# Projections of a fused attention and expert layer in five matmuls instead of six, with the work of a head pair in another order

## The edit

The 192 channels are cut in 128 and 64 instead of 96 and 96. The first 128 keep three products. The last 64 stand twice in one tile (high part in the upper 64 partitions, low part in the lower 64) against weights that stand twice too, so that two matmuls cover them: five in all. The token tiles `xa` and `xs` are double-buffered, `oT` gets a seventh slot. In a pass, q and k are both projected between the first and the second group of transposes; the third tile of scores moves behind the third group; all work for other batches stands between the second and the third group, with token transposes in pair 2, one token tile of values in each of pairs 3 to 5, and the output projection in pairs 0 (two tiles) and 1 (one). ScalarE and VectorE follow the same order. The diff, cut; ScalarE's extra work moves as VectorE's does, and the ring's list follows it.

```diff
-        xnb = sb(at, "xnb", [P, MT, D])
-        xb = [sb(at, f"xb{s}", [KH, 2, SEQ], F32R) for s in range(2)]
+        xnb = sb(at, "xnb", [P, MT, 2 * P])
+        xa = [[sb(at, f"xa{i}{s}", [P, SEQ], F32R) for s in range(2)] for i in range(2)]
+        xs = [sb(at, f"xs{i}", [P, SEQ], F32R) for i in range(2)]
...
-        wq = [sb(at, f"wq{s}", [KH, 2, 3 * DI], F32R) for s in range(2)]
-        v = [sb(at, f"v{i}", [P, MT, DI]) for i in range(2)]
-        oT = sb(at, "oT", [P, NPAIR, SEQ])
...
-            def split_product(o, lhsT, rhs, kts):
-                steps_ = [(kt, a, c) for kt in range(kts) for a, c in PARTS]
-                for i, (kt, a, c) in enumerate(steps_):
-                    last = pe.matmul(o, lhsT(kt, a), rhs(kt, c), start=i == 0, stop=i == len(steps_) - 1)
-                return last
+            def terms(b, cols):
+                hi, lo, both_ = xa[b % 2][0], xa[b % 2][1], xs[b % 2]
+                return ((hi, wq[0][:, 0, cols]), (hi, wq[1][:, 0, cols]), (lo, wq[0][:, 0, cols]),
+                        (both_, wq[0][:, 1, cols]), (both_, wq[1][:, 1, cols]))
...
-                        last = pe.transpose(o[0:KH, m * P:(m + 1) * P], xnb[:, m, kt * KH:(kt + 1) * KH], ident[:])
+                        last = pe.transpose(o[:, m * P:(m + 1) * P], xnb[:, m, kt * P:(kt + 1) * P], ident[:])
...
-                o = place("values", b, m, half)
-                c0 = 2 * DI + half * 384
-                last = split_product(o[:, 0:384], lambda kt, a: xb[a][:, kt, m * P:(m + 1) * P],
-                                     lambda kt, c: wq[c][:, kt, c0:c0 + 384], 2)
-                done(last, "values", b, m, half)
+                for half in range(2):
+                    o = place("values", b, m, half)
+                    c0 = 2 * DI + half * 384
+                    for i, (x_, w_) in enumerate(terms(b, slice(c0, c0 + 384))):
+                        last = pe.matmul(o[:, 0:384], x_[:, m * P:(m + 1) * P], w_, start=i == 0, stop=i == 4)
+                    done(last, "values", b, m, half)
...
-                last = split_product(o[:, 0:SEQ], lambda kt, a: wq[a][:, kt, c0:c0 + P],
-                                     lambda kt, c: xb[c][:, kt, :], 2)
+                for i, (x_, w_) in enumerate(terms(s // NPAIR, slice(c0, c0 + P))):
+                    last = pe.matmul(o[:, 0:SEQ], w_, x_[:], start=i == 0, stop=i == 4)
...
-                        last = pe.matmul(o[:, 0:D], oT[:, p, m * P:(m + 1) * P], wot[:, p, :], start=p == 0, stop=p == NPAIR - 1)
+                        last = pe.matmul(o[:, 0:D], oT[:, (b * NPAIR + p) % OSLOTS, m * P:(m + 1) * P], wot[:, p, :], start=p == 0, stop=p == NPAIR - 1)
...
@@ -708,33 +715,34 @@
                     if scored:
                         score(s + 1, 0)
                         score(s + 1, 1)
+                    transpose_probs(s, 0)
                     if ahead:
                         project("q", s + 2)
-                    transpose_probs(s, 0)
-                    if ahead:
                         project("k", s + 2)
                     transpose_probs(s, 1)
-                    if scored:
-                        score(s + 1, 2)
 
                     if p == 0 and route:
-                        project_out(b - 1)
+                        project_out(b - 1, (0, 1))
+                    if p == 1 and route:
+                        project_out(b - 1, (2,))
+                    if p == 2 and more:
+                        transpose_tokens(b + 1)
+                    if p >= 3 and more:
+                        values(b + 1, p - 3)
                     if p == 3 and route:
                         route_transpose(b - 1)
                     if p == 4 and route:
                         route_logits(b - 1)
                     if p == 5 and route:
                         route_rank(b - 1)
-                    if p == 3 and more:
-                        transpose_tokens(b + 1)
-                    if p >= 4 and more:
-                        for i in range(3 * p - 12, 3 * p - 9):
-                            values(b + 1, i // 2, i % 2)
+
                     transpose_probs(s, 2)
+                    if scored:
+                        score(s + 1, 2)
                     spread_sums(s)
                     apply_probs(s)
...
-                    act.activation(xb[0][:, kt, :], bank[6 + j][0:KH, 0:SEQ], ACT.Copy).then_inc(x_hi[j], 1)
+                    act.activation(xs[b % 2][:] if kt else xa[b % 2][0][:], bank[6 + j][:, 0:SEQ], ACT.Copy).then_inc(x_hi[j], 1)
...
                     scored, ahead, more, route = s + 1 < NPAIRS, s + 2 < NPAIRS, b + 1 < B, b > 0
                     if scored:
                         exp(s + 1, 0)
+                    transposed(s, 0)
+                    if scored:
                         exp(s + 1, 1)
                     if ahead:
                         projected("q", s + 2)
-                    transposed(s, 0)
-                    if ahead:
                         projected("k", s + 2)
                     transposed(s, 1)
...
                     transposed(s, 2)
+                    if scored:
+                        exp(s + 1, 2)
                     sums_spread(s)
...
-                    last = dve.tensor_scalar(xnb[:, m, :], h[:, t, :], mv[:, t, 0:1], rstd[:, t:t + 1], ALU.subtract, ALU.mult)
+                    dve.tensor_scalar(xnb[:, m, 0:P], h[:, t, 0:P], mv[:, t, 0:1], rstd[:, t:t + 1], ALU.subtract, ALU.mult)
+                    last = dve.tensor_scalar(xnb[:, m, P:2 * P].rearrange("p (a d) -> p a d", a=2),
+                                             h[:, t, P:D].rearrange("p (o d) -> p o d", o=1).broadcast_to([P, 2, D - P]),
+                                             mv[:, t, 0:1], rstd[:, t:t + 1], ALU.subtract, ALU.mult)
...
-                    dve.tensor_tensor(xb[1][:, kt, :], bank[6 + j][0:KH, 0:SEQ], xb[0][:, kt, :].bitcast(F32), ALU.subtract).then_inc(x_free[j], 1)
+                    if kt == 0:
+                        dve.tensor_tensor(xa[b % 2][1][:], bank[6 + j][:, 0:SEQ], xa[b % 2][0][:].bitcast(F32), ALU.subtract).then_inc(x_free[j], 1)
+                    else:
+                        low = slice(D - P, P)
+                        dve.tensor_tensor(xs[b % 2][low, :], bank[6 + j][low, 0:SEQ], xs[b % 2][low, :].bitcast(F32), ALU.subtract).then_inc(x_free[j], 1)
...
-                dve.tensor_tensor(oT[:, s % NPAIR, :], bank[6 + j][:, 0:SEQ], rrow[s % 2][:], ALU.mult).then_inc(x_free[j], 1)
+                dve.tensor_tensor(oT[:, s % OSLOTS, :], bank[6 + j][:, 0:SEQ], rrow[s % 2][:], ALU.mult).then_inc(x_free[j], 1)
...
                     if scored:
                         row_max(s + 1, 0)
                         row_max(s + 1, 1)
+                    transposed(s, 0)
                     if ahead:
                         projected("q", s + 2)
-                    transposed(s, 0)
-                    if ahead:
                         projected("k", s + 2)
                     transposed(s, 1)
...
-                    if scored:
-                        row_max(s + 1, 2)
 
                     if p == 0 and route:
-                        output(b - 1)
+                        output(b - 1, (0, 1))
+                    if p == 1 and route:
+                        output(b - 1, (2,))
                         route_norm(b - 1)
+                    if p == 1 and more:
+                        normalised(b + 1)
+                    if p == 2 and more:
+                        tokens(b + 1)
                     if p == 2 and route:
                         route_rows(b - 1)
+                    if p >= 3 and more:
+                        values(b + 1, p - 3)
                     if p == 4 and route:
                         route_choose(b - 1)
                         route_masks(b - 1)
                     if p == 5 and route:
                         route_weights(b - 1)
-                    if p == 2 and more:
-                        normalised(b + 1)
-                    if p == 3 and more:
-                        tokens(b + 1)
-                    if p == 4 and more:
-                        values(b + 1, 0)
-                    if p == 5 and more:
-                        values(b + 1, 1)
-                        values(b + 1, 2)
                     transposed(s, 2)
                     if scored:
+                        row_max(s + 1, 2)
                         invert_sums(s + 1)
                     heads_scaled(s)
...
+    def stacked(w):
+
+        return np.stack([w[0:P], np.concatenate([w[P:D], w[P:D]])], 1)
```

More of the change, by code:

```diff
@@ L47 @@
 NPAIRS = B * NPAIR
+OSLOTS = NPAIR + 1
 SPLIT = ("tokens", "q", "k")
@@ L68, in products @@
             if p == 0 and route:
-                for m in range(MT):
+                for m in range(2):
                     yield "projected", b - 1, m
+            if p == 1 and route:
+                yield "projected", b - 1, 2
+            if p == 2 and more:
+                for kt in range(2):
```

(80 more changed lines are left out.)

## The computation

```
h = concat([tokenizer(x), txt], axis=1)            # 8 batches x 384 tokens x 192
xn = layernorm(h)
q, k, v = einsum("bpv,havn->bhapn", xn, w_qkv)     # 12 heads of 64
attn = softmax(q k^T / sqrt(64))                   # 384 x 384 for each head
h = h + concat_heads(attn v) @ w_o
router = layernorm(h) @ Wr.T;  top 2 of 8 experts, weights = softmax of the two logits
h = h + sum over the two experts of  weight * (gelu(layernorm(h) Wi.T + bi) Wo.T + bo)
```

## The kernel as it stood

| | us |
|---|---|
| time before, median of 3 runs (1090.17 to 1097.82) | 1095.88 |
| the profiled execution's own time | 1097.58 |
| its span in the profile | 1095.7 |
| PE matmuls busy | 941.3 (86%) |
| PE weight loads busy (they overlap matmuls) | 787.8 (72%) |
| VectorE busy | 546.0 (50%) |
| ScalarE busy | 436.8 (40%) |
| PE busy within 300 to 415 us, mean granted clock 0.94 | 106.24 of 115.00 |

### One profiled run, no edit

The page is one execution under the profiler, slowest core; times in us unless marked ns, Lnnn a source line. Parts: engine busy times, 40 slices in busy tenths (PEclk is TensorE's granted clock), DMA queues, the critical chain, the costliest instruction groups (busy, mean ns, idle before and its releaser), DMA issues.

```text
span 1095.7 us, 19612 instructions
## 1 busy us (share of the span) xinstructions
PE 941.3 (86%) x6236; PEld 787.8 (72%) x6237; DVE 546.0 (50%) x1464; ACT 436.8 (40%) x1171; POOL 192.7 (18%) x364
## 2 busy tenths in 40 slices
PE   2568999999999999989899989982499999999990
PEld 1467667677677677667687667662399999999990
DVE  0344655645645645655645645636344444444444
ACT  1314554653644553553643553635122222222220
POOL 6700000003003003004003003015212121211110
PEclk9777999999989999999989999986599999999995
DMA  7910000000000000000000000006211111111118
GB/s 192 227 36 1 1 1 2 1 1 23 1 1 23 1 1 23 1 2 23 1 1 23 1 1 23 1 9 245 66 37 43 36 43 36 43 36 43 39 37 262
DMA packets 32577, 43.45 MB, mean 40 GB/s; under 512 B 7843, under 2 KB 29221, under 8 KB 32133
## 3 DMA queue, kind: packets, MB, share of 16 engines
q1 hardware_dynamic: 22918, 28.84, 9.3%
q0 software_dynamic: 6400, 11.46, 3.3%
q10 hardware_dynamic: 3200, 2.36, 0.7%
HBM read 29.22 MB, written 14.62 MB: 40 GB/s over the span
## 4 chain that ended last, share of the span: by engine, by line
PE 64%; ACT 14%; DVE 9%; DMA 4%; issue 3%; POOL 3%; SPq 1%; ACTq 0%; DVEq 0%; POOLq 0%
PE bank L763 11%; ACT pr L890 11%; PE bank L798 10%; PE bank L652 9%; PE bank L615 6%; PE bank L572 6%; PE bank L627 6%; PE bank L664 4%; PE bank L636 4%; PE bank L789 3%; DVE nmax L1172 3%; DVE qT L1091 2%; DVE pT L1188 2%; DMA g<-in_xp,i 2%; ACT qT L867 2%
## 5 line engine op out<-in xcount | busy, mean ns | idle before, releaser
L890 ACT ACTIVATE pr<-bank,nmax 128x384 f32<-128x384 f32 x288 | 163.6, 578 | 195.5 <-DVE nmax L1172 195.5
L627 PE MATMUL bank<-ident,pr 128*128 128x128 f32 x864 | 136.5, 287 | 24.3 <-ACT pT L897 18.5
L1172 DVE TENSOR_REDUCE nmax<-bank 128x1 f32<-128x384 f32 x288 | 142.6, 550 | 12.8 <-PE bank L615 9.0
L627 PEld LDWEIGHTS bank<-ident,pr 128*128 128x128 f32 x864 | 101.3, 145 | 57.4 <-ACT pT L897 33.1
L763 PE MATMUL bank<-wih,xT 96*128 x456 | 133.6, 354 | 0.4 <-issue 0.4
L572 PE MATMUL bank<-xb,wq 96*128 96x384 f32 x576 | 126.0, 355 | 0.2 <-DVE qT L1091 0.2
L798 PE MATMUL bank<-wo,hT 128*128 x672 | 118.4, 326 | 0.0
L798 PEld LDWEIGHTS bank<-wo,hT 128*128 128x128 f32 x672 | 111.2, 189 | 0.0
L652 PE MATMUL bank<-pT,v 128*64 128x384 f32 x576 | 107.1, 495 | 0.0
L572 PEld LDWEIGHTS bank<-xb,wq 96*128 96x128 f32 x576 | 97.4, 191 | 12.4 <-issue 11.8
L615 PE MATMUL bank<-kT,qT 64*128 64x384 f32 x864 | 102.4, 359 | 3.0 <-ACT pr L890 3.0
(11 more groups left out here) (156 smaller groups left out, 1303.2 us busy)
## 6 DMA issues: line engine op xcount, KB each, us to landing
xr<-routed_rows SPq DMA_DIRECT2D x58, 97.0 KB, 1.9
wi<-in_WiT SPq DMA_DIRECT2D x1, 4608.0 KB
wo<-in_WoT SPq DMA_DIRECT2D x1, 4608.0 KB, 16.0
z<-routed_results ACTq DMA_DIRECT2D x8, 288.0 KB, 9.0
z<-routed_results SPq DMA_DIRECT2D x8, 288.0 KB, 8.6
out<-h SPq DMA_DIRECT2D x8, 288.0 KB, 7.8
routed_rows<-in_spare_rows SPq DMA_DIRECT2D x1, 1164.0 KB, 31.0
a<-in_A SPq DMA_DIRECT2D x1, 1024.0 KB
```

Of the source, the lines that this page charges most:

```text
L627: last = pe.transpose(TB[e][:, m * P:(m + 1) * P], pr[s % 2][e][:, m, j * P:(j + 1) * P], ident[:])
L890: act.activation(pr[s % 2][e][:, m, :], bank[2 * ((s * MT + m) % 2) + e][:, 0:SEQ], ACT.Exp, bias=nmax[:, s % 2, e, m:m + 1], accum_out=rs ...
L1172: dve.tensor_reduce(nmax[:, s % 2, e, m:m + 1], bank[2 * (unit % 2) + e][:, 0:SEQ], AX_X, ALU.max, negate=True).then_inc(s_max, 1)
```

## Forecast, written ahead of the run

The prediction took TensorE, nearly always at work in the attention loop, to bound the kernel, with short waits for copies on top. It summed 1096 - 26 - 16 - 18 + 20 = 1056 us, 8 times in 10 between 1038 and 1076.

## On the chip

Faster: a run takes 5.3% less time than it did.

| | before | after |
|---|---|---|
| time, median of four runs each, us | 1094.26 | 1036.72 (1034.89 to 1037.15) |
| ratio, 95% interval | | 0.9472 (0.9434 to 0.951) |
| span of the profiled execution, us | 1095.7 | 1034.7 |
| PE matmuls busy, us | 941.3 | 876.2 |
| VectorE busy, us | 546.0 | 550.1 |

The kernel is 57.5 us faster; the prediction was 1056 us, with 1038 to 1076 as its range. The two profiled executions differ by 61.0 us, and nearly all of that lies in the loop of 48 passes: from the head product of pair 0 to that of pair 47 it took 733.33 - 113.64 = 619.7 us before and 673.29 - 111.88 = 561.4 us after, 58.3 us less.

A forecast was written before the change was run, and what follows sets the result against it.

The forecast's parts named there:

- 16 + 18 - 20 = 14 us: Attention loop: 16 us and 18 us gained from the order and filled waits, less 20 us lost to VectorE's earlier work.
- Direction: Whole kernel: faster by over 1% at chance 0.88, within 1% at 0.06, slower by over 1% at 0.06.
- The strongest way to the other side: Attention loop: third tile's late maxima and exponentials delay the next pair, near 2 us in 46 pairs, ending near 1128.
- 144 x 0.18 = 26 us: 96 q and k projections and 48 value products: each drops one of six matmuls at 0.18 us, 26 us saved.
- 16 us: Pair 3: most of 2.7 us from waiting for routing copies and stretched transposes goes, in six batches, 16 us saved.
- 18 us: In 34 or so pairs with extra work, that work fills the wait for copies, 0.5 us each, 18 us saved.
- 20 us: VectorE's normalisation, expert choice and token split precede its third copy: 1 us lost in three pairs of seven batches, 20 us.

## Looking back

### Why the prediction missed its range, and what made the kernel faster

The main cause is the order of work inside a pass. With the packing in place and the batch work at its old pairs, changing that order alone took the kernel from 1086.5 to 1044.1 us, 42.4 of the 57.5 us. Packing six matmuls into five, alone in the old order, gave 8.5 us (1095.0 to 1086.5), and the new places of the batch work 7.3 us (1044.1 to 1036.7). These are three steps of one path from the kernel before to the changed one, so they must add up, but for 0.8 us between the repeated timings of the kernel before. By another path they are nearly the same: the packing gave 8.2 us in the new order, the order 43.3 us with the new places (1080.0 to 1036.7), the places 6.5 us in the old order (1086.5 to 1080.0).

Two steps of the prediction failed, in opposite directions. It took 26 us for the dropped matmuls, which gave 8.5. And it took 16 + 18 - 20 = 14 us for the order and the places together, which gave 50: it took 0.5 us for the wait inside a pass and 2.7 us for late copies in pair 3 alone, where with five matmuls the new order saved at best 3.7 us in pairs 3 and 4 together (29.33 to 25.61), 1.8 us in pair 5 and 0.5 us in pair 0 of each batch. That the forecast of 1056 us ended within 20 us of 1036.7 is luck: the first error made good half of the second.

*Direction, right.* The time was forecast to fall, and no engine's new work turned it. The strongest way to the other side, that the late maxima and exponentials of the third score tile would hold up the next pass by 2 us each, did not happen. After the change scores waited for exponentials 2.6 us in the whole execution, and 0.2 us of it between 112 and 670 us. The largest trace of it is a stretch of 0.4 us in the scores behind pair 1 of a batch.

*"144 x 0.18 = 26 us" for the dropped matmuls, too large by a factor of three.* The price of one was right (0.174 us after). But 96 of the 144 are in q and k, and there the pass is held by a chain on the other engines: scores, four maxima, exponentials, copies. With the packing alone the wait for the first group's copy grew from 0.34 to 0.68 us, and the second transposes still began 4.60 us after the first scores. With a sixth matmul put back into the changed kernel the wait ahead of the batch work shrank from 0.75 to 0.43 us, and the 5.29 us from the first scores to the batch work stayed 5.29. Only the 48 value products counted, 48 x 0.18 = 9 us; measured were 8.5 us in the old order and 8.2 in the new. The step that failed here is the premise that work taken from TensorE shortens the time because TensorE is nearly always at work. The prediction quoted the wait of 0.34 us ahead of the second transposes, and did not ask what a shorter q and k would do to it.

*"16 us" from the wait of 2.16 us for the routing copies, with the right size for the wait and the wrong reason.* The prediction credited the value products put between and the tokens moved a pair earlier. With both put back where they had been and the pass kept new, the wait was 0.27 us instead of 2.16. By ScalarE's rows, what ended it was that the two exponentials of the third tile, which had waited 1.51 us for fresh scores, no longer stood ahead of the routing copies. Putting the third tile alone back into the changed kernel agrees: waits of 1.97 us for the tokens and of 1.06 us for the values came with it, each for copies behind those exponentials. The six waits of 0.5 us for the copies of ranks in the kernel before are gone in the new pass too.

*"18 us" from the wait inside each pass filled with batch work (34 passes at 0.5 us), too small.* The wait was half seen. The prediction laid it to copies behind q's low part; that holds for VectorE's copy of the first group, the one that stretched the second transposes, but the 0.34 us ahead of them ended with ScalarE's copy, which stood behind four exponentials and q's high part. The number of passes was low as well, since 42 have a wait ahead of the batch work after the change. Passes without batch work gained nothing from the order (10.04 and 10.06 us), so all of the gain lies in the passes that have some. With the pass put back alone in the changed kernel, 41 to 43 us were lost again (1080.0 us, ratio 0.9848 against 0.9472). Nine of them lie in the last batch, in part from the lower clock behind a wait of 2.09 us. Either half alone gives most of it: from 1080.0 us, moving q behind the first transposes leads to 1047.9, moving the third score tile behind the third leads to 1052.8, and both to 1036.7. So the two overlap. A likely reason, not shown, is that either one lets something else run while the first group of transposes is copied. The 11 us that the third tile costs when q stays moved contain some of the lower clock.

*"20 us" lost to VectorE's work ahead of its third copy, too large.* Pair 1, which took normalisation and one output tile, went from 10.03 to 11.52 us, and pair 2, which took the tokens, from 10.02 to 11.77; but 2.0 us of output projection and some 0.8 us of tokens came with them. Pair 4, with the choice of experts, fell from 14.53 us at best to 12.65, with one value product less. PE rows stretch behind pair 1, where normalisation stands: the head products take 2.70 us instead of 2.10, and the scores after them 1.73 instead of 1.34. The first stretch is not new, for before the change it stood behind pair 2, where normalisation stood then (2.73 us at 374.38 us). The second is: the third tile's maxima come behind the normalisation, and the weight loads of the second half of those scores wait 0.47 us for its exponentials. That is 0.4 us in each of six batches.

*The granted clock, not in the prediction's sum as a term of its own.* In the loop before it was 0.97 in the mean and after it 1.00. In batches 1 to 6 before, pairs 3 and 4 took together 29.07 us at best and 33.58 at worst; against the best the six batches lose 13 us. In the new pass with the old places five of these six batches had a stretch of 3.7 us at a granted clock of 0.54 to 0.65 and lost 1.5 us each, and the last batch lost 3 us to a clock of 0.58 over 8 us; against that the old places were 0.5 us shorter in each of six batches. So what the new places are worth, 7.3 us, is by this estimate the lower clock that they avoid. That these extra lengths are the lower clock is read from the windows; what brings the clock down was not isolated. The longest waits of the changed kernel, 1.29 us, were not followed by a drop in any batch, and with the old places waits of the same length were, in five of six.

By the measured terms the sum is 1095 - 8.5 - 42.4 - 7.3 = 1037 us. The lower end of the range was 1038.

### What to carry to other kernels

An engine that is busy 93% of a loop can still be held by a chain of the others: measure from the start of the pass to the instruction that waits. If that distance is fixed, matmuls taken out ahead of it only lengthen the wait (the 96 of 144 in q and k gave next to nothing here), and the gain lies in changing what runs while the chain runs. Look in each in-order queue for an instruction that waits on something fresh and stands ahead of copies that are already due: moving the third tile of scores, with its maxima and two such exponentials, behind them gave 27 us from the old pass, and 11 us when q had moved already, with not one instruction less.

### What the runs showed of the hardware

The granted clock fell behind short waits in a loop that is otherwise dense, though not behind every one. In the kernel before, PE was idle for 2.16 us ahead of 386.54 us, and the window from there was granted 0.71 in the mean, back at 1.00 behind it:

```profile
386.50:392.30 5.80, 5.76 (x36) 3.84 (x36) 1.65 (x4) 2.12 (x5) 0.00 (x0) 0.71 0.00 0
392.30:404.00 11.70, 11.23 (x80) 9.90 (x78) 7.69 (x27) 6.20 (x20) 0.00 (x0) 1.00 0.01 1
```

With the third tile of scores put back alone it was 0.56 from 356 to 359 us, behind a wait of 1.97 us, and with the whole pass put back 0.50 from 703 to 710 us, behind one of 2.09 us. Waits of up to 1.29 us in the changed kernel had no such stretch behind them. PE was busy throughout the first of the two windows above, so busy time hides the loss: 5.76 of 5.80 us busy at part of the speed.

The Trainium skill, TensorE: Matmul & The Clock Gate, "Wait — 56ns, not 53.3ns?", gives the distance of back-to-back matmuls as the columns over 2.4 GHz and about 2.5 ns, which would be an estimated 162.5 ns for 384 columns. The fp32r projections here passed every 174 to 180 ns at a granted clock of 1.00, 7 to 11% more, and the trace decides.
